# Attention operand rows made once per half-batch, written to DRAM in planes and loaded back as 32-row groups

## The edit

For each half-batch (512 tokens), VectorE now transposes all 128 features once and makes four tiles: high and low part, and both again weighted by the mask factor. SyncE writes them to DRAM tensors kd, kw (keys) and qd (queries) of shape (batch, feature, 4 ways, token); "high" goes to two of the ways. The fourth way holds constants, the planes, which GpSimd fills and SyncE writes early. A section's operands for head group n are then 128 consecutive rows of such a tensor, and three DMAs load them for each half. The row order inside a head changes from part-major to feature-major. Only the first group of batch 0 is still built on the engines, in both halves. The normalised rows of batch 0 move from GpSimd to ScalarE, the moments of all 8 token tiles are taken before the first operands, the bound that gives the shift is computed on 2 partitions, and the second routing stage and the split of the MLP weights move to earlier units.

```diff
-BUILDS = ((0, 0, (None, 2)), (0, 1, (5, 8)), (0, 2, (15, 18)), (0, 3, (25, 28)), (1, 0, (67, 70)), (1, 1, (78, 81)),
-          (1, 2, (89, 92)), (1, 3, (100, 103)))
-BIAS_UNIT = 41
+TURNS = ((0, 1, 3), (1, 0, 41), (1, 1, 68))
+BIAS_UNIT = 26
 SECOND_UNIT = 36
-ROUTE = ((47, 51, 53, 58, 63), (111, 115, 117, 122, 127), (132, 136, 138, 142, 148))
-SPLIT_W2, SPLIT_W1 = 153, 163
+ROUTE = ((47, 51, 53, 58, 63), (90, 94, 98, 101, 106), (132, 136, 138, 142, 148))
+SPLIT_W2, SPLIT_W1 = 111, 121
...
+            sp.wait_ge(planes_ok, 1)
+            for tensor in (kd, kw):
+                for b in range(B):
+                    sp.dma_start(plane(tensor, b), repeated(planes[0])).then_inc(planes_wr, 16)
+            for b in range(B):
+                sp.wait_ge(planes_ok, b + 2)
+                sp.dma_start(plane(qd, b), repeated(planes[b + 1])).then_inc(planes_wr, 16)
...
+            def write_rows(b, half):
+
+                k, at = HALVES * b + half, half_cols(half)
+                hi, lo, whi, wlo = stage[half]
+                sp.wait_ge(stu_ok, k + 1)
+                sp.dma_start(kd[b][:, 0:2, at], twice(hi)).then_inc(wr_u[b][half], 16)
+                sp.dma_start(kd[b][:, 2, at], as_f32(lo)).then_inc(wr_u[b][half], 16)
+                sp.dma_start(qd[b][:, 0:3:2, at], twice(hi)).then_inc(wr_u[b][half], 16)
+                sp.dma_start(qd[b][:, 1, at], as_f32(lo)).then_inc(wr_u[b][half], 16)
+                sp.wait_ge(stw_ok, k + 1)
+                sp.dma_start(kw[b][:, 0:2, at], twice(whi)).then_inc(wr_w[b][half], 16)
+                sp.dma_start(kw[b][:, 2, at], as_f32(wlo)).then_inc(wr_w[b][half], 16)
+
+            def load_rows(b, n, half):
+
+                def source(tensor):
+                    return tensor[b].rearrange("f w t -> (f w) t")[128 * n:128 * (n + 1), half_cols(half)]
+
+                sp.wait_ge(planes_wr, 16 * 3 * B)
+                sp.wait_ge(wr_u[b][half], 64)
+                if b:
+                    sp.wait_ge(filled, last_unit(C * (NG + n + 1) - 1) + 1)
+                sp.dma_start(as_f32(KK[n][:, 1, half_cols(half)]), source(kd)).then_inc(op_ld[n][half], 16)
+                sp.dma_start(as_f32(QQ[n][:, half_cols(half)]), source(qd)).then_inc(op_ld[n][half], 16)
+                sp.wait_ge(wr_w[b][half], 32)
+                sp.dma_start(as_f32(KK[n][:, 0, half_cols(half)]), source(kw)).then_inc(op_ld[n][half], 16)
+
+            write_rows(0, 0)
+            load_rows(0, 1, 0)
+            write_rows(0, 1)
+            load_rows(0, 1, 1)
+            for t in range(STAGES):
+                sp.dma_start(att[t][:], tokens(x, t)).then_inc(ld_att, 16)
+            for n in range(2, NG):
                 for half in range(HALVES):
+                    load_rows(0, n, half)
...
+            write_rows(1, 0)
             routing(0)
+            write_rows(1, 1)
             for n in range(NG):
-                reload(n)
+                for half in range(HALVES):
+                    load_rows(1, n, half)
             routing(1)
...
+            for half in range(HALVES):
                 dve.wait_ge(ld_x[half], 16)
+            moments(lambda c: xz[:, 0, c], 0, C, link)
+            link(inverse_root(0, C, link, bound))
+            v.scalar_tensor_tensor(rstd[:, 2], mv[:, :, 0], -1.0, rstd[:, 1], ALU.mult, ALU.mult).then_inc(root_ok, 1)
+            normalised(replicas, lambda c: spread(xz[:, 0, c, 0:GF]), 0, QC).then_inc(zr_ok, 1)
...
+            normalised(replicas, lambda c: spread(xz[:, 0, c, 0:GF]), QC, C).then_inc(zr_ok, 1)
...
+            def feature_rows(use):
+
+                _, b, half, _ = use
+                hi, lo, whi, wlo = stage[half]
+                if b:
+                    dve.wait_ge(wr_u[0][half], 64)
+                    dve.wait_ge(wr_w[0][half], 32)
+                take(use, v.tensor_scalar(bH[:], side_ready(use), caf[:, b:b + 1], modF[:, SA, b:b + 1], ALU.mult,
+                                          ALU.add))
+                link(v.tensor_copy(hi, bH[:]))
+                v.tensor_tensor(lo, bH[:], as_f32(hi), ALU.subtract).then_inc(stu_ok, 1)
+                link(v.tensor_scalar(bR[:], bH[:], wcol[:, 2:3], None, ALU.mult))
+                link(v.tensor_copy(whi, bR[:]))
+                v.tensor_tensor(wlo, bR[:], as_f32(whi), ALU.subtract).then_inc(stw_ok, 1)
...
+            feature_rows(("zT", 0, 0, 0))
+            dve.wait_ge(t1_ok, 1)
+            dve.wait_ge(stw_ok, 1)
+            link(v.tensor_copy(bR[:].bitcast(F32R), oT[:]))
+            operand(KK[0][:, 1], half_cols(1), bR[:], m_key, oT[:])
+            link(operand(QQ[0], half_cols(1), bR[:], m_query, oT[:]))
+            link(v.tensor_scalar(bH[:], oT[:], wcol[:, 3:4], None, ALU.mult))
+            link(v.tensor_copy(bR[:].bitcast(F32R), bH[:]))
+            operand(KK[0][:, 0], half_cols(1), bR[:], m_key, bH[:]).then_inc(built, 1)
...
-            def take_build(use):
-                _, b, n, half = use
-                if b:
-                    dve.wait_ge(filled, last_unit(C * (NG + n + 1) - 1) + 1)
-                build_half(b, n, side_ready(use), m_query, link, lambda ins: take(use, ins), half_cols(half), n
-                           ).then_inc(built[n], 1)
-                dve.wait_ge(built[n], HALVES * b + half + 1)
...
             def operands_ready(blk):
                 sec, b, qh, n, c, q = section_of(blk)
-                if c == 0:
-                    pe.wait_ge(built[n], HALVES * b + (HALVES if qh else 1))
-                    if b == n == qh == 0:
+                if b == n == 0:
+                    if c == 0 and qh == 0:
+                        pe.wait_ge(built, 1)
                         pe.wait_ge(go, 1)
                     else:
-                        pe.wait_ge(shift_ld[n][qh], 16 * G * (b + (n + qh > 0)))
-                if c == QC:
-                    pe.wait_ge(built[n], HALVES * (b + 1))
+                        pe.wait_ge(built, HALVES)
+                    return
+                loads = 48 * (b + (n > 0))
+                pe.wait_ge(op_ld[n][0], loads)
+                if c or qh:
+                    pe.wait_ge(op_ld[n][1], loads)
```

More of the change, by code:

```diff
@@ L259, in adaln_block @@
         flag_ok = sem("flag_ok")
-        shrow_ok = sem("shrow_ok")
-        shr_ok = sem("shr_ok")
         vrow_ok = sem("vrow_ok")
         val_ok = sem("val_ok")
-        acc_ok = sem("acc_ok")
         cols_ok = sem("cols_ok")
         go = sem("go")
-        built = [sem(f"built{n}") for n in range(NG)]
-        shift_ld = [[sem(f"shift_ld{n}{k}") for k in range(HALVES)] for n in range(NG)]
+        masks_ok = sem("masks_ok")
+        diag_ok = sem("diag_ok")
+        shb_mm = sem("shb_mm")
+        csh_ok = sem("csh_ok")
+        gate_ok = sem("gate_ok")
+        vrow_mm = sem("vrow_mm")
+        t1_ok = sem("t1_ok")
+        built = sem("built")
+        planes_ok = sem("planes_ok")
+        planes_wr = sem("planes_wr")
+        stu_ok = sem("stu_ok")
+        stw_ok = sem("stw_ok")
+        wr_u = [[sem(f"wr_u{b}{k}") for k in range(HALVES)] for b in range(B)]
+        wr_w = [[sem(f"wr_w{b}{k}") for k in range(HALVES)] for b in range(B)]
+        op_ld = [[sem(f"op_ld{n}{k}") for k in range(HALVES)] for n in range(NG)]
+        ex_wmr = sem("ex_wmr")
+        ex_cols = sem("ex_cols")
         ex_zT = sem("ex_zT")
@@ L366, in _, with plane, repeated @@
                     sp.dma_start(w2p[:, k], sw2 if i == 0 else ew2[expert(i)]).then_inc(ld_ffn, 16)
[L368 to L373, removed]
+            def plane(tensor, b):
+                return tensor[b][:, WAYS - 1].rearrange("f (r t) -> f r t", r=T // (2 * D))
+            def repeated(tile):
+                return as_f32(tile).rearrange("p e d -> p (e d)").unsqueeze(1).broadcast_to((128, T // (2 * D), 2 * D))
+            sp.wait_ge(planes_ok, 1)
[5 more added lines that the diff above has]
+                sp.dma_start(plane(qd, b), repeated(planes[b + 1])).then_inc(planes_wr, 16)
             exact = exact_wanted(sp)
             with sp.If(exact > 0):
-                sp.wait_ge(shrow_ok, 1)
                 sp.wait_ge(spart_ok, 1)
@@ new lines, in _ @@
+                for k in range(2):
+                    for b in range(B):
+                        sp.dma_start(qd[b].rearrange("(h d) w t -> d w h t", d=HD)[k, WAYS - 1],
+                                     shift_d[k][H * b:H * (b + 1)]).then_inc(ex_ld, 16)
+                    for q in range(G):
+                        at = 32 * q + WAYS * k + WAYS - 1
+                        sp.dma_start(as_f32(QQ[0][at:at + 1, :]), shift_d[k][q:q + 1]).then_inc(ex_ld, 16)
+                sp.wait_ge(ex_ld, 16 * (1 + 2 * B + 2 * G))
@@ L405, in routing @@
                 sp.dma_start(cw_d[p], cwT[:, p]).then_inc(cw_wr[p], 16)
[L407 to L410, removed]
             def row_chunk(k):
@@ L480, in root_guess, with fill_plane @@
                                 ).then_inc(guess_ok, 1)
[L482 to L489, removed]
+            def fill_plane(k, col):
```

(145 more changed lines are left out.)

236 lines of the change are left out of this document (85 added, 151 removed).

## The program it belongs to

```python
mod = (_silu(c) @ wmod).reshape(2, 6, 1, 128)
sa, ca, ga, sb, cb, gb = ...                 # ga, gb: sign kept, size at least 0.25
h = _layernorm(x) * (1 + ca) + sa            # x: (2, 1024, 128)
# 16 heads of 8 features; q = k = v = h
scores = einsum(q, q) * 8 ** -0.5
m = where(idx_q % 8 == idx_k % 8, 1.0, sigmoid(inter_palace_weight))
x = x + ga * (softmax(scores * m) @ v)
h = _layernorm(x) * (1 + cb) + sb
x = x + gb * (shared_mlp(h) + top3_of_15_experts(h))
```

## Baseline

| | |
|---|---|
| runs of the kernel | 392.98, 394.1, 398.74 us (median 394.1) |
| the profiled execution | 396.5 us, span 394.7 us |
| TensorE matmul busy | 349.7 us (89%) |
| ScalarE busy | 287.2 us (73%) |
| VectorE busy | 239.5 us (61%) |
| GpSimd busy | 48.0 us (12%) |
| exponentials (L602) | 171 instructions, 236.2 us busy, 34.9 us idle ahead of them |
| DMA | 22.43 MB |

### Its profile

One profiled execution on the slowest core, in us unless ns is written; L12 is line 12 of the kernel. 1 busy time (PEld: TensorE's weight loads), 2 busy tenths in 40 slices (PEclk: granted clock), 3 DMA queues, 4 the chain that ended last, 5 costly groups with the idle time before them and its releaser, 6 DMA issues.

```text
span 394.7 us, 6421 instructions
## 1 busy us (share of the span) xinstructions
PE 349.7 (89%) x2412; PEld 160.8 (41%) x2412; DVE 239.5 (61%) x581; ACT 287.2 (73%) x261; POOL 48.0 (12%) x77
## 2 busy tenths in 40 slices
PE   3558698899999898889999999988998999999995
PEld 3522232322233232333323233322356757777773
DVE  6935728466544475564843443432469999778784
ACT  3354758799999898979998999999933344445342
POOL 4898100002500030300010010000000000000000
PEclk9999959999999999999999999999999999999998
DMA  5000030003000000000000040000391039733000
GB/s 169 4 2 2 5 107 5 1 6 107 2 2 0 6 4 2 6 1 4 3 2 2 1 111 2 1 5 2 138 417 59 0 124 398 306 118 98 27 2 27
DMA packets 9663, 22.43 MB, mean 57 GB/s; under 512 B 1222, under 2 KB 5992, under 8 KB 8092
## 3 DMA queue, kind: packets, MB, share of 16 engines
q1 hardware_dynamic: 9192, 21.57, 15.1%
q10 hardware_dynamic: 436, 0.39, 0.3%
HBM read 20.55 MB, written 1.17 MB: 55 GB/s over the span
## 4 chain that ended last, share of the span: by engine, by line
PE 46%; issue 25%; DVE 14%; ACT 10%; POOL 3%; ACTq 0%; SPq 0%; DMA 0%; DVEq 0%; POOLq 0%
PE acc L1195 14%; ACT prob L602 9%; PE slot L1093 9%; PE spare L1046 4%; PE slot L1222 3%; PE slot L1221 3%; PE slot L1223 3%; PE slot L1246 3%; PE slot L1243 2%; PE slot L1244 2%; PE slot L1238 2%; DVE KK L789 2%; DVE glo L1010 2%; DVE prob L1002 1%; DVE bH L806 1%
## 5 line engine op out<-in xcount | busy, mean ns | idle before, releaser
L602 ACT ACTIVATE prob<-slot 128x1536 f32<-128x1536 f32 x171 | 236.2, 1458 | 34.9 <-PE slot L1093 34.1
L1195 PE MATMUL acc<-prob,val 128*9 128x512 f32 x1024 | 138.8, 615 | 6.1 <-DVE oT L877 3.5
L1093 PE MATMUL slot<-QQ,KK 32*128 32x512 f32 (+1 forms) x768 | 92.4, 415 | 19.7 <-ACT prob L602 8.3
L1093 PEld LDWEIGHTS slot<-QQ,KK 32*128 32x128 f32 x768 | 44.8, 192 | 122.5 <-ACT prob L602 81.6
L631 ACT ACTIVATE ghi<-prob 128x512 fp32r<-128x512 f32 x52 | 32.9, 632 | 50.6 <-DVE prob L1002 49.9
L877 DVE COPY oT<-acc 128x512 f32<-128x512 f32 x16 | 11.1, 692 | 42.2 <-PE acc L1195 42.2
L1010 DVE SCALAR_TENSOR_TENSOR glo<-prob,ghi 128x512 fp32r<-128x512 f32 x52 | 35.5, 683 | 0.4
L1002 DVE SCALAR_TENSOR_TENSOR prob<-slot,bcol,KK 128x512 f32<-128x512 f32 x37 | 27.6, 749 | 6.8 <-PE slot L1223 6.4
L479 POOL TENSOR_TENSOR rstd<-rstd,power 128x4 f32<-128x4 f32 (+1 forms) x7 | 7.8, 1110 | 191.0 <-DVE rstd L710 191.0
L1221 PE MATMUL slot<-h2hi,w1h 128*128 128x512 f32 x64 | 30.6, 478 | 0.0
L1195 PEld LDWEIGHTS acc<-prob,val 128*9 128x9 f32 x1024 | 15.6, 89 | 35.9 <-issue 30.4
(11 more groups left out here) (172 smaller groups left out, 316.9 us busy)
## 6 DMA issues: line engine op xcount, KB each, us to landing
KK<-cw_d SPq DMA_DIRECT2D x7, 1024.0 KB, 11.5
rows<-cw_d SPq DMA_DIRECT2D x5, 1024.0 KB, 5.1
KK<-cw_d SPq DMA_DIRECT2D x3, 768.0 KB, 9.5
rows<-in_L_ffn_eW SPq DMA_DIRECT2D x2, 960.0 KB, 5.8
att<-in_L_attn_x SPq DMA_DIRECT2D x4, 256.0 KB, 3.2
out<-att SPq DMA_DIRECT2D x4, 256.0 KB, 3.4
QQ<-shrow SPq DMA_DIRECT2D x60, 4.0 KB
rows<-cw_d SPq DMA_DIRECT2D x1, 768.0 KB, 7.4
```

Of the source, the lines that this page charges most:

```text
L602: nc.scalar.activation(ring[:, at:at + n * CH], slot[u % 2][:, 0:n * CH], ACT.Exp, scale=SCALE).then_inc(exp_done, 1)
L1093: return mm(dst, KK[n][r, s, c * M:(c + 1) * M], QQ[n][r, lo:hi], start=True, stop=True, tile_position=(32 * q, 0))
L1195: last = mm(acc[32 * q:32 * q + HD + 1], val[:, b, n, c, q, :], prob[:, (G * cl + q) % RING], start=c == 0, stop=c == C - 1, tile_position ...
```

## Expected

ScalarE was taken to set the time from first to last exponentials, with the way through DRAM as the new limit. Sum: 26 - (6 + 1 + 1) - 2 = 16 us saved, 394 - 16 = 378 us, range 369 to 390.

## Measured

Change in run time: -3.7%.

The changed kernel takes 381.13 us (median; 380.38 to 381.48). The kernel before took 394.99 us on the same chip (392.98 to 398.74). The ratio is 0.9634, 95% interval 0.9583 to 0.9684: faster by 13.9 us.

A forecast was written before the change was run, and what follows sets the result against it.

The forecast's parts named there:

- 26 us in three stretches: ScalarE's idle time while operands are built: 13.4 us in 18-52 us, 6.8 in 52-80, 5.8 in 130-178.
- The DRAM way: Operands written to DRAM and loaded back, 15 us per half-batch; with the remaining build, 6 us of stalls in 18-52 us.
- The case of slow transfers: At 11.5 us for 1 MB the halves land 20 and another 26 us late; the kernel takes about 415 us.
- The rest of the two later stretches: Losses left in 52-80 and 130-178 us: 6.8 us and 5.8 us were each to shrink to 1 us.
- The start 2 us later: Moments, bound and second normalisation precede the first operands, so first exponentials come about 2 us after the earlier 20.1 us.
- VectorE has room then: With four feature passes and one further half build left, other builds becoming transfers, VectorE was expected to have spare time.

## Review

### Why the prediction was right, and where it missed

The prediction said 378 us (369 to 390), faster, and 381.1 us came out. The main cause of the 13.9 us is the one it named: the half builds left the stream of exponentials. Between the exponentials ScalarE stood idle for 29.5 us before and 13.4 us after. Of the 16.1 us between them, 13.1 us come from the stretches where the removed half builds stood (10.6 to 2.0 us in units 10 to 26, 6.1 to 1.6 us in units 67 to 110, a unit being three score blocks). Another 7.6 us come from the first ten units, of which 2.5 us are paid by the later start, and 5.1 us were lost again in units 27 to 66.

Runs show the 8.2 us of units 10 to 26, and that such builds cost time in the stream; how the rest divides is read off the traces. With six of VectorE's seven operations left out of 12 half builds, the kernel before lost 2.4 in place of 10.6 us in units 10 to 26 and took 389.2 us against 395.8 us. With VectorE's part of the 14 removed builds put back into the changed kernel, which nothing waited for, it took 397.5 us, and with the builds in full 417.5 us. These two carry the new passes as well and so cost more than the change gained. The exponentials took 266.6 us from the first to the last before and 248.6 us after, and the tail 108.0 us in both.

Step by step:

- **Where time was lost before: 26 us in three stretches.** Right as a count. But the reason given, TensorE released late at 34.09 us by a 5.6 us chain on VectorE, held for one wait (TensorE 1.43 us, ScalarE 2.69 us). That chain is the second half build of the first group, which the change keeps and only moves ahead, so the example isn't one of the 14 that went. In units 10 to 26 it was VectorE's operations that cost. In units 67 to 110 it was not: with them left out these units lost 6.1 us as before. There a build's transposes and those of a finished section shared one bank, and three times TensorE waited 0.98 us between them, each time after VectorE had been idle for 1.9 to 3.4 us. The change takes away both, so the sum came out in spite of the single reason.
- **The DRAM way costs about 6 us in the first stretch.** Too much: the stretch from 18 to 52 us lost 3.4 us after the first exponential. Only 1.2 us of it waits for a load; 2.0 us stand at 30.11 us, where the granted clock was 0.51 (24 to 30 us), and their cause is open. A whole transfer's 5.1 us per MB had been scaled to 3 MB, 15 us, but transfers that are issued one behind the other overlap: the two half-batches took 11.5 and 10.8 us for their 3 MB, and the first 1.5 MB landed within 5.6 us of the first issue, where scaling gives 7.7 us. The case of slow transfers, 11.5 us for each MB and 415 us in all, did not come. The Trainium skill, page "DMA: Bandwidth & Descriptors", section "Anatomy of one DMA — SWDGE (gpsimd) path", counts a fixed part of about 2 us for each DMA beside the part that grows with its size (stated for GpSimd's path). A duration scaled up counts that part again, which the numbers here agree with, though no run separates it. The second half was put at 50 us and came at 47.4 us.
- **The rest of the two later stretches: 1 us each.** They lost 0.7 and 1.2 us. Right.
- **The start 2 us later.** 2.5 us. Right.
- **"VectorE has room then".** This is the step that failed. VectorE's sum fell from 239.5 to 190.0 us, but 80 to 130 us lost 6.8 us in place of 1.1 us. The second batch's feature pass (the six operations that make the new tiles, at unit 41) held VectorE for 5.7 us ahead of the copy that frees the accumulator; TensorE waited 2.7 us. With that one pass at unit 49 the kernel took 376.3 us, 4.9 us less, and that stretch lost 1.9 us. The term was missing from the sum.

The sum again from the measured terms, as in the forecast: 26.0 - (3.4 + 0.7 + 1.2) - 2.5 = 18.2 us; less 5.7 us for the new stall (6.8 - 1.1), and with 1.1 us gained from 178 us on and 1.8 us of shorter busy time, 15.4 us; the spans differ by 15.5 us. That this is so near the 16 us of the forecast is partly luck: the missing 5.7 us are offset by 5.1 us that it did not count on.

Other reasons that were tried: with the routing and split units put back to their old places the kernel took 382.9 us, 1.7 us more (3.2 us by the ratios to the kernel before), so they are a small part. What gave the 7.6 us in the first ten units is not settled. With VectorE's part of the builds put back they lost 2.2 us in place of 2.0, so it was not that part; with the builds in full 5.6 us, as a build's transposes waited there for the spare bank. The rest goes with the reordered start, and which piece of it stays open: the run that put one piece of it back (the branch ahead of the second half build, 381.6 us) does not resolve it.

### What to carry to other kernels

Work on an engine that is busy only half of the time is not free when its queue also holds the short instruction that another engine waits for: look at what stands directly behind it, here a 0.7 us copy that frees a bank. When a change thins an engine's queue, follow each hand-over (accumulator, spare bank) at the new places of the remaining long passes, since one pass eight units later was worth 4.9 of 381 us. Operands that every section rebuilds can go through DRAM: here 23 MB of extra traffic made ScalarE wait 1.2 us for a load, at the section whose rows had just been made.

### What the hardware showed beyond that

Some of VectorE's instructions take up to twice as long while GpSimd computes. The cast of the feature pass (L846 of the changed kernel, by its source line: count, min/median/max ns, first and last start) is the same instruction with two source times:

```profile
L846 DVE CAST w1h<-bH x2: 837/889/941, 20.6 to 85.3; 128x512 fp32r<-128x512 f32 x2
L846 DVE CAST w1l<-bH x2: 427/427/427, 35.4 to 129.1; 128x512 fp32r<-128x512 f32 x2
```

At 20.6 and 85.3 us GpSimd was making values (L566, L567); at 35.4 and 129.1 us it was idle. The Trainium skill, page "SBUF — State Buffer", section "SBUF: two separate sides", says that VectorE in a two-port mode, or with two inputs from SBUF, and GpSimd (for two inputs, a GpSimd operation that reads SBUF) lock one pair of ports against each other; these rows agree. In the same pass the subtraction with two inputs took 1.10 us at unit 41 and 0.69 us at unit 49, and the first operation, which reads the spare bank in PSUM, 0.81 and 0.80 us. So the pass at unit 41 was 5.7 us long; at unit 49, with GpSimd quiet, it ran from 95.52 to 99.09 us, 3.6 us.

A stall was followed by a slower clock here. In the changed kernel TensorE stood still for 2.7 us ahead of 90.93 us; the clock granted in 92.4 to 100 us was 0.62 on average, between the levels of 1.2 and 2.4 GHz, and eight weighing matmuls (L1260 at 94.90 us) took 1.90 us in place of 1.05. The windows of that kernel (length, then busy us (count) of TensorE, its weight loads, VectorE, ScalarE, GpSimd; clock, DMA share, GB/s):

```profile
92.40:100.00 7.60, 7.60 (x50) 2.47 (x46) 3.87 (x19) 4.93 (x4) 1.02 (x1) 0.62 0.27 102
100.00:104.00 4.00, 3.92 (x42) 1.55 (x38) 0.88 (x2) 3.99 (x4) 0.00 (x0) 1.00 0.00 0
```

TensorE was busy for all of the 7.6 us and ScalarE for 4.9: for this while TensorE was the limit, and ScalarE's stall of 2.93 us was followed by three more (0.32, 1.21 and 0.30 us), 4.8 us in all. The clock column is not always a witness: in the kernel before it says 1.00 for 24 to 31 us, where eight weighing matmuls took 1.90 us as well.
